# Graph layer, edge pass: source rows gathered once per segment, and three buffers of penalty rows

## The diff under test

The ring of gathered rows is indexed by segment instead of item. GpSimd gathers 392 segments, each once, with 4 indirect DMAs. Where an item needs rows, ScalarE and VectorE compute the slot from the segment's number in a register; VectorE loads one more block of four registers per group for that. GpSimd now waits for each segment's rows itself and counts them in `rows_in`, on which ScalarE waits. When a slot comes free is told by a third table beside the items (the step after the last item that reads the slot); GpSimd loads four of its entries per four segments. The index blocks come in one DMA for four segments, into 16 buffers instead of 2. The penalty rows have three buffers instead of two. The memory map is changed to hold this: the ring is one contiguous region, and buffers of the edge pass and of the experts have moved.

```diff
-CLEARS = 11
+CLEARS = 12
+NPEN = 3
+NI = 16
...
             def load_idx(g):
-                s = item_regs(sp, 0, G * g)
-                if g >= 2:
-                    for n in range(G * (g - 2), G * (g - 1)):
-                        sp.wait_ge(gathered[n % NGS], 64 * (n // NGS) + 64)
-                for i in range(G):
-                    sp.dma_start(idx[g % 2][:, 4 * i:4 * i + 4], io["src_s"][ds(s[i], 1)].rearrange("s p c -> p (s c)")).then_inc(idx_in[g % 2], 16)
+                wait(sp, rows_in, G * (g - NI) + G)
+                wait(sp, idx_in[g % 2], 16 * (g // 2))
+                sp.dma_start(idx[g % NI][:, :].rearrange("p (s c) -> p s c", c=4), io["src_s"][G * g:G * g + G].rearrange("s p c -> p s c")).then_inc(idx_in[g % 2], 16)
...
             def load_pen(g, s):
-                wait(sp, x_dif, g - 1)
+                wait(sp, x_dif, g - NPEN + 1)
...
-            def gather(n):
-
-                g = n // G
-                if n % G == 0:
-                    pool.wait_ge(idx_in[g % 2], 64 * (g // 2) + 64)
-                wait(pool, gathered[n % NGS], 64 * (n // NGS))
-                wait(pool, msg_ready, n - RING + 1)
-                wait(pool, stepped, min(n, STEPS) if n >= RING else 0)
+            def rows_landed(m):
+
+                pool.wait_ge(gathered[m % NGS], 64 * (m // NGS) + 64)
+                pool.sem_inc(rows_in, 1)
+
+            def gather(m, after=None):
+
+                g = m // G
+                if m % G == 0:
+                    pool.wait_ge(idx_in[g % 2], 16 * (g // 2) + 16)
+                if after is not None:
+                    pool.wait_ge(stepped, after & 511)
                 pool.sem_inc(went_on, 1)
                 for c in range(4):
-                    k = 4 * (n % G) + c
-                    pool.indirect_dma_start(slot(n)[:, c, :], None, h_tab, bass.IndirectOffsetOnAxis(ap=idx[g % 2][:, k:k + 1], axis=0)).then_inc(gathered[n % NGS], 16)
+                    k = 4 * (m % G) + c
+                    pool.indirect_dma_start(slot(m)[:, c, :], None, h_tab, bass.IndirectOffsetOnAxis(ap=idx[g % NI][:, k:k + 1], axis=0)).then_inc(gathered[m % NGS], 16)
+                    if c == 2 and m > 0:
+                        rows_landed(m - 1)
...
-            for n in range(RING_B + 4, ITEMS):
-                gather(n)
+            for m in range(RING_B + 4, RING):
+                gather(m)
+            pool.wait_ge(items_ready, 1)
+            for g in range(RING // G, NSG):
+                free = item_regs(pool, 2, G * g, G)
+                for i in range(G):
+                    gather(G * g + i, free[i])
+            rows_landed(NS - 1)
...
-            def keep_asrc(n):
+            def keep_asrc(n, s):
                 i = n % G
-                act.wait_ge(gathered[n % NGS], 64 * (n // NGS) + 64)
+                act.wait_ge(rows_in, (s & 511) + 1)
...
-            def m_msg(n):
+            def m_msg(n, s):
                 g, i = n // G, n % G
                 v.wait_ge(ex_kept, g + 1)
-                v.wait_ge(gathered[n % NGS], 64 * (n // NGS) + 64)
...
+                    if k + G > LM and k - LM < ITEMS:
+                        m0 = max(0, k - LM)
+                        s_msg = item_regs(v, 0, m0)
```

More of the change, by code:

```diff
@@ L53 @@
 RING_B = 7
+RING_AT = NCH * H - (RING - RING_B) * 4 * HR
+RING_END = NCH * H + RING_B * 4 * HR
+NSG = NS // G
+assert NSG * G == NS
+NI = 16
 NGS = 6
@@ L134, in build_program @@
         r1 = sb("r1", [128, T * HO])
-        al = sb("al", [128, NCH * H])
-        items = sb("items", [1, 2 * ITP], I32)
+        al = sb("al", [128, RING_END])
+        items = sb("items", [1, 3 * ITP], I32)
         nid = sb("nid", [128, T])
@@ L144, in build_program, with slot, slot_of @@
         eb, adst = sb("eb", [128, KC]), sb("adst", [128, KC])
-        dst_s = al[:, NCH * H - EP // 256:].bitcast(I16)
+        dst_s = al[:, NCH * H - EP // 256:NCH * H].bitcast(I16)
         gather_mem = ExitStack()
         dst_f = sb("dst_f", [128, NCH], at=gather_mem)
[L150 to L159, removed]
+        gbuf = al[:, NCH * H:RING_END].rearrange("p (c w) -> p c w", w=HR)
+        idx = [sb(f"idx{q}", [128, 4 * G], I32, gather_mem) for q in range(NI)]
+        ring = al[:, RING_AT:RING_END].rearrange("p (j w) -> p j w", w=HR)
+        def slot(m):
+            b = (m + RING - RING_B) % RING
+            return ring[:, 4 * b:4 * b + 4, :]
+        def slot_of(m):
+            return ring[:, ds(((m + (RING - RING_B)) & (RING - 1)) * 4, 4), :]
         consts_in, x_in, wa_in, edges_in, wkv_in = sem("consts_in"), sems("x_in", XC), sem("wa_in"), sem("edges_in"), sem("wkv_in")
@@ L202, in build_program @@
         lastb = early[0:64, 3656:3656 + ITP]
+        lastm = al[0:64, 0:ITP]
         thr = sb("thr", [64, 3], at=mem_a2)
@@ L245, in build_program @@
         iota_n = sb("iota_n", [128, P], at=mem_e)
-        spare = (RING - RING_B) * 4 * HR
+        spare = 0
         apad = [al[:, spare + 896 + 128 * q:spare + 1024 + 128 * q] for q in range(2)]
-        pen = [al[:, spare + 1408 + 129 * q:spare + 1408 + 129 * (q + 1)] for q in range(2)]
+        pen = [al[:, spare + 1408 + 129 * q:spare + 1408 + 129 * (q + 1)] for q in range(2)] + [sb("pen2", [128, 129], at=mem_e)]
         small = [al[:, spare + 128 * n + 32 * (n // 3):spare + 128 * (n + 1) + 32 * (n // 3)] for n in range(6)]
@@ L263, in build_program @@
         ex4 = small[4:6]
-        top = sb("top", [1, H], at=mem_e)
-        dl = sb("dl", [1, 2, H], at=mem_e)
-        fac = sb("fac", [P, H], at=mem_e)
+        top = al[0:1, spare + 800:spare + 800 + H]
+        dl = al[0:1, spare + 816:spare + 816 + 2 * H].rearrange("p (a h) -> p a h", a=2)
+        fac = al[0:P, spare + 840:spare + 840 + H]
         mem_e.close()
@@ L269, in build_program @@
         acc = r1[0:P, 0:T * HO].rearrange("p (t c) -> p t c", t=T)
-        mem_2 = ExitStack()
-        wd = sb("wd", [128, NE, JF * C], at=mem_2)
         mem_d = ExitStack()
+        al2 = sb("al2", [128, 4864], at=mem_d)
+        xg = [sb(f"xg{u}", [128, SROW], at=mem_d) for u in range(2)]
+        xo = [sb(f"xo{u}", [128, SROW], at=mem_d) for u in range(2)]
+        og = [sb(f"og{u}", [128, C], at=mem_d) for u in range(2)]
+        xa = sb("xa", [P, 2, C], at=mem_d)
+        ag = sb("ag", [P, 2, C], at=mem_d)
+        xst2 = sb("xst2", [P, 2, 6], at=mem_d)
+        mvr = sb("mvr", [P, 2, 2], at=mem_d)
+        dn = sb("dn", [P, 2, 2, H], at=mem_d)
         wgt = sb("wgt", [128, JF, 32], at=mem_d)
@@ L278, in build_program @@
         bg = sb("bg", [P, NE], at=mem_d)
-        below_prod = sb("below_prod", [128, 232], at=mem_d)
         w1f = sb("w1f", [128, KC, FF], at=mem_d)
[L281 to L285, removed]
         lg = sb("lg", [P, T, NE], at=mem_d)
-        rt = [al[0:P, T * NE * i:T * NE * (i + 1)] for i in range(5)] + [al[0:P, 8000:8000 + T * NE]]
         rs = [sb(f"rs{i}", [P, 64], at=mem_d) for i in range(4)]
@@ L293, in build_program @@
         sidx = sb("sidx", [P, T], I32, mem_d)
-        xg = [sb(f"xg{u}", [128, SROW], at=mem_d) for u in range(2)]
-        xgn = [al[:, 8400 + C * u:8400 + C * (u + 1)] for u in range(2)]
-        xo = [sb(f"xo{u}", [128, SROW], at=mem_d) for u in range(2)]
         oidx = [sb(f"oidx{u}", [128, 1], I32, mem_d) for u in range(2)]
-        og = [sb(f"og{u}", [128, C], at=mem_d) for u in range(2)]
         mem_d.close()
-        mem_2.close()
+        rt = [al[0:P, T * NE * i:T * NE * (i + 1)] for i in range(6)]
+        xgn = [al[:, 2400 + C * u:2400 + C * (u + 1)] for u in range(2)]
+        wd = al[:, RING_END - NE * JF * C:].rearrange("p (e q) -> p e q", e=NE)
         x2 = r1[0:P, 0:T * HO].rearrange("p (t c) -> p t c", t=T)
[L303 to L306, removed]
+        lgs = al2[:, 4608:4608 + W2T]
+        hT = al2[:, 0:JF * 256].rearrange("p (j n) -> p j n", j=JF)
+        xdT = al2[:, 2048:2048 + KC * 256].rearrange("p (k n) -> p k n", k=KC)
+        bdr = al2[:, 2560:2560 + NE * C]
         node_in = sem("node_in")
@@ L318, in build_program @@
         idx_in, gathered, asrc_kept = sems("idx_in"), sems("gathered", NGS), sem("asrc_kept")
+        rows_in = sem("rows_in")
         tables_in, tables_made, tables_stored, dst_in = sem("tables_in"), sem("tables_made"), sem("tables_stored"), sem("dst_in")
@@ L333, in build_program @@
         prod_ready, zeroed = sem("prod_ready"), sem("zeroed")
-        links_in, pen_in = sems("links_in"), sems("pen_in")
+        links_in, pen_in = sems("links_in"), sems("pen_in", NPEN)
         x_kept, x_local, ends_read, links_made, carry_read, x_dif, x_exp, ex_kept = (
@@ L354, in item_regs @@
         def item_regs(eng, which, first, count=4):
-            top = [NS - 1, T - 1][which]
+            low, top = [(0, NS - 1), (0, T - 1), (1, STEPS)][which]
             return nc.values_load_multi_w_load_instructions(
-                items[0:1, ds(which * ITP + first, count)], engines=[eng.engine], min_val=0, max_val=top,
```

(76 more changed lines are left out.)

## The computation

```
xn = layernorm(x)                                  # 6250 nodes, 256 channels, 8 heads
alpha = sum(h[src]*a_src) + sum(h[dst]*a_dst) + sum(relu(attr @ eW.T + eb) * h[dst])
alpha = where(alpha >= 0, alpha, 0.2 * alpha)      # 200,000 edges, sorted by dst
ex    = exp(alpha - segment_max(alpha, dst)[dst])
out   = segment_sum(h[src] * ex / segment_sum(ex, dst)[dst], dst)
x = x + out + linear_attention_block(xn)
x = x + top1_expert_ffn(layernorm(x))              # 8 experts
```

## The kernel as it stood

| what | before |
|---|---|
| median of the timed runs | 4161.73 us |
| profiled execution, its own time | 4158.91 us |
| its span in the trace | 4157.1 us |
| busy PE / DVE / ACT / POOL | 3517.1 / 2547.6 / 2043.5 / 2185.5 us |
| first and last gather of the edge pass | 310.7 us, 3349.3 us |
| gathers | 1760 |

### One profiled run, no edit

One profiled execution on the slowest core, in us unless ns is written; L12 is line 12 of the kernel. 1 busy time (PEld: TensorE's weight loads), 2 busy tenths in 40 slices (PEclk: granted clock), 3 DMA queues, 4 the chain that ended last, 5 costly groups with the idle time before them and its releaser, 6 DMA issues.

```text
span 4157.1 us, 87425 instructions
## 1 busy us (share of the span) xinstructions
PE 3517.1 (85%) x22054; PEld 2416.0 (58%) x22055; DVE 2547.6 (61%) x6056; ACT 2043.5 (49%) x5653; POOL 2185.5 (53%) x2124
## 2 busy tenths in 40 slices
PE   4788899958888888888888888888888869919999
PEld 3447788835555555555555555555555547808888
DVE  5657655557777777777777777777777754411121
ACT  2312333326666666666666666666666644503232
POOL 3302000047777777777777777777777711151111
PEclk8899999989999999999999999999999989959999
DMA  4631011145555555555555555555555531021110
GB/s 151 199 124 48 28 35 32 33 100 125 135 134 139 136 134 138 136 139 138 138 136 141 141 141 144 140 140 139 138 143 139 143 140 30 27 63 36 34 39 25
DMA packets 352296, 449.23 MB, mean 108 GB/s; under 512 B 170970, under 2 KB 275163, under 8 KB 350456
## 3 DMA queue, kind: packets, MB, share of 16 engines
q0 software_dynamic: 95568, 267.78, 25.6%
q10 hardware_dynamic: 108338, 124.27, 9.8%
q1 hardware_dynamic: 147943, 52.09, 5.2%
HBM read 389.57 MB, written 55.13 MB: 107 GB/s over the span
## 4 chain that ended last, share of the span: by engine, by line
PE 34%; DMA 17%; issue 13%; SPq 13%; POOL 8%; DVE 7%; ACT 4%; ACTq 3%; POOLq 0%; DVEq 0%
SPq L428 9%; DMA al<-h_tab,idx 6%; DMA al<-pen_d 6%; PE bank L1175 5%; PE bank L1187 5%; PE bank L989 4%; POOL al L521 4%; PE bank L1134 4%; PE bank L998 4%; PE bank L1083 3%; SPq L414 3%; PE bank L1024 2%; DMA gbuf<-h_tab,idx 2%; POOL gbuf L521 2%; PE bank L902 1%
## 5 line engine op out<-in xcount | busy, mean ns | idle before, releaser
L521 POOL DMA_INDIRECT al<-h_tab,idx x976 | 1107.1, 1134 | 309.9 <-issue 279.9
L521 POOL DMA_INDIRECT gbuf<-h_tab,idx x784 | 843.5, 1076 | 400.3 <-issue 379.8
L1024 PE MATMUL bank<-oneh_t,hbt 125*128 125x512 bf16 x2640 | 719.7, 413 | 189.0 <-DVE oneh_t L1442 167.4
L746 ACT ACTIVATE enc<-bank,eb 128x512 f32<-128x512 f32 x880 | 554.7, 682 | 299.6 <-issue 192.5
L1449 DVE SCALAR_TENSOR_TENSOR prod<-enc,adst,bank 128x512 f32<-128x512 f32 x880 | 628.6, 734 | 11.9 <-PE bank L1014 11.9
L1083 PE MATMUL bank<-msg,oneh 128*125 128x264 f32 x2352 | 629.2, 414 | 7.3 <-DVE r L1536 3.9
L1083 PEld LDWEIGHTS bank<-msg,oneh 128*125 128x125 f32 x2352 | 473.2, 205 | 160.4 <-issue 47.3
L1024 PEld LDWEIGHTS bank<-oneh_t,hbt 125*128 x2640 | 245.6, 102 | 529.3 <-issue 353.4
L763 ACT ACTIVATE dist<-iota_n,dtile 128x125 f32<-128x125 f32 x1760 | 552.7, 389 | 0.7 <-PE bank L1083 0.5
L1046 PE MATMUL bank<-prod,hsel 128*32 128x128 f32 x7040 | 283.8, 279 | 58.6 <-issue 58.3
L1536 DVE TENSOR_TENSOR r<-r,bank 125x264 f32 x440 | 187.3, 426 | 221.7 <-PE bank L1014 195.1
(11 more groups left out here) (254 smaller groups left out, 5599.7 us busy)
## 6 DMA issues: line engine op xcount, KB each, us to landing
dstb<-dst ACTq DMA_DIRECT2D x440, 125.0 KB
al<-pen_d SPq DMA_DIRECT2D x1760, 4.0 KB
att<-attrx ACTq DMA_DIRECT2D x880, 24.0 KB
al<-h_tab,idx POOLq DMA_INDIRECT x976
link<-links SPq DMA_DIRECT2D x880, 0.2 KB
gbuf<-h_tab,idx POOLq DMA_INDIRECT x784
attrx<-al ACTq DMA_DIRECT2D x8, 1176.0 KB, 12.3
hsplit<-hb POOLq DMA_DIRECT2D x25, 375.0 KB, 5.5
```

What stands on the lines that cost most here:

```text
L521: pool.indirect_dma_start(slot(n)[:, c, :], None, h_tab, bass.IndirectOffsetOnAxis(ap=idx[g % 2][:, k:k + 1], axis=0)).then_inc(gathered[n ...
L746: m = act.activation(enc[n % 2][:, k, :], bank[k][:, :], ACT.Relu, bias=eb[:, k:k + 1])
L1024: pe.matmul(bank[2 + 2 * q + k][:, :], hbt[:, ds(t & (HT - 1), 1), a, k * 128:(k + 1) * 128].rearrange("p t c -> p (t c)"), oneh_t[q][:, : ...
```

## Forecast, written ahead of the run

The prediction took GpSimd's gathers to bound the edge pass: 1190 us at GpSimd's pace plus 1208 us at the floor, 2398 against 2490 us, 92 us less, taken as 108 us. It forecast 4054 us, range 3985 to 4115 us.

## Measured

Change in run time: -2.2%.

The change makes the kernel faster: 4066.41 us (median of four runs, 4064.12 to 4071.87) against 4161.59 us for the kernel before. The ratio is 0.9775, with a 95% interval of 0.9763 to 0.9787. The prediction said 4054 us, with a range of 3985 to 4115 us.

The account below looks back on a forecast made before the run.

Parts of the forecast that it names:

- GpSimd bounds the pass: Edge pass, 1800 to 2600 us: 566 gathers at 1.414 us each fill the stretch; four per item cost 5.66 us.
- the waits for penalty rows: VectorE in the edge pass: loses 62.8 us because SyncE waits 163.2 us for gathers before index loads.
- the saving is cut off at a floor of the step: Edge pass: 192 gathers fewer save at most 271 us; under 1.12 items a segment GpSimd sets the pace, otherwise the floor.
- The cost of a segment on GpSimd: GpSimd's gathers plus an estimated 0.3 us a segment for register loads and counting landed rows: 5.95 us in all.
- How long GpSimd still sets the pace: Early edge pass: some 200 segments at 5.95 us, 1190 us, serve about 212 items.
- The floor: Step of the edge pass without 84.9 us of waits over 141.5 items: 5.06 us, rising to about 5.3 us.
- VectorE's block: VectorE loads a register block per group in the edge pass, adding 0.28 us an item to the floor.
- The sum gave 92 us: Edge pass: 1190 us plus 1208 us is 2398 us, against 2490 us before, 92 us less.
- 16 us of slack: Allowance for ring slack, cheaper GpSimd registers or a lower floor; the forecast gain was taken as 108 us, not 92 us.
- The rest: Later edge pass: the other 228 items go at the floor, 1208 us.
- The pass before: Edge pass of the kernel before: 440 items at 5.66 us each, 2490 us.
- The strongest way to a slower kernel: GpSimd's waits for landed rows or VectorE's computed slots add 0.9 us a segment: about 4210 us; slower by over 0.2%: 0.08.

## Afterwards

### Why the prediction was right in its main cause and right in its time only through errors that offset each other

The main cause of the gain is that GpSimd, which set the pace of the edge pass, issues 1568 gathers in place of 1760. Before, 1412 gathers filled 2000 us, 1.418 us each, with hardly a pause between them longer than the ordinary gap of 0.3 us; after, GpSimd waits 228.7 us of 2000 us for the other engines. With 196 gathers added, the changed kernel took 4127.03 us in place of 4066.41 us; by the ratios to the kernel before, 0.9931 against 0.9775, that is 69% of the gain (each added gather also waited for the one before it). With every fourth gather left out of the kernel before, and nothing else changed, the time fell from 4157.80 us to 4038.34 us. These runs take a gather's instruction and its data away together; that the instruction counts is read from the trace, where the next gather mostly starts 0.3 us after the end of the last one and doesn't wait for its rows.

- **That GpSimd bounds the pass, and that the waits for penalty rows are only how others feel it: right.** VectorE waited 62.8 us of 800 us for penalty rows. A third buffer and earlier index loads in the kernel before removed that wait and brought 0.09%, with an interval that reaches no change (0.9980 to 1.0002). With two buffers again, the changed kernel took 4063.66 us. With the third buffer in the kernel before, VectorE waited longer for TensorE instead (127.2 us of 800 us in place of 73.3 us), and GpSimd still issued 1414 gathers in 2000 us.
- **That the saving is cut off at a floor of the step: right.** 192 gathers at 1.418 us are 272 us, and 95 us came. Leaving out every fourth gather gave 5.36 us an item in the changed kernel and 5.34 us in the one before, whereas the changed kernel itself takes 5.42 us. The changed kernel stands 25 us above that floor (4066.41 us against 4041.26 us), which is what its gathers still cost, and it falls in the first 120 items.
- **The cost of a segment on GpSimd, forecast as 5.95 us: too high.** It was 5.59 us, by an estimate from 2000 us with 1293 gathers: 1369.6 us busy, 350.2 us of gaps, 50.5 us of waits for landed rows, and 0.32 us for each of the 115 gaps that lie inside a wait for the other engines. The forecast took the price of a register block, 1.10 us, from ScalarE; on GpSimd a load took 319 ns (median of 94), one per four segments. Waiting for landed rows took 50.5 us for 323 segments, 0.16 us each. A gather itself took 1.059 us in place of 1.110 us in the same stretch, 0.20 us less a segment.
- **How long GpSimd still sets the pace, forecast as 212 items or 1190 us: too long.** It did so at the start, but only for some 120 items: up to 1540 us the changed kernel got through 121 items, and 126.5 with every fourth gather left out; after that the two ran equally fast. With 5.59 us a segment and 5.36 us an item the floor takes over at 1.04 items a segment, in place of 5.95 / 5.3 = 1.12, and so earlier. The first 212 items took 1150 us.
- **The floor, forecast as 5.06 us and 0.28 us for VectorE's block, together about 5.3 us: the sum nearly held by luck, both parts failed.** Taking the waits off one stretch gave 5.06 us, but the kernel before runs at 5.34 us when GpSimd is relieved. Waits that are removed are followed by others, by the chain of waits here by ScalarE's own sequence (no run took work off ScalarE), so the pace without them came out slower than the subtraction says. VectorE's block, in turn, with all else that the change does to a step, added no more than the 0.02 us between the two floors.
- **How the errors offset each other.** The sum gave 92 us, and 16 us of slack were added. The first 212 items were forecast at 1190 us and took 1150 us, 40 us less. The rest was forecast at 1208 us and took 1230 us, 22 us more. The pass before was taken at 5.66 us an item, from one stretch, where its whole length gave 5.62 us, again 22 us (2490 us against 2468 us). 92 + 40 - 22 - 22 = 88 us, against 87.9 us by the pace of the product and 95 us by the medians. So the sum came close by luck; the slack of 16 us was a guess that nothing bore out.
- **The strongest way to a slower kernel, 0.9 us more for each segment from waits for landed rows or computed slots: it didn't happen.** Three further gathers are issued before GpSimd waits for a segment's rows, and by then the rows had landed or were about to, as the 50.5 us in 2000 us show. The page "DMA: Bandwidth & Descriptors" of the Trainium skill, in its section on the anatomy of one DMA on the path of GpSimd, puts the fixed cost of such a DMA at about 2.0 us and most of it into the completion; the trace of the kernel before agrees as to the completion, with a slow gather whose instruction took 2.40 us and whose rows had landed 4.33 us after its start, 1.93 us after its end.

### What to carry to other kernels

Find the engine that has no idle time but its plain issue gaps in the stretch, and count its instructions: here the other waits of that stretch were its shadow, and removing one of them alone, 62.8 us of 800 us, brought nothing. Before pricing the removal of a bound, measure the next one by leaving a part of the bound engine's work out (every fourth gather here); subtracting visible waits underrated it by 0.28 us an item. Compare the two by stage as well: a bound can be lifted in one part of a pass and hold in another. Take the price of a small instruction from the engine that will run it, and look in the trace whether a doubled instruction is really there twice.

### What the runs showed of the hardware

- A load of a block of four registers took 319 ns on GpSimd and 960 ns on VectorE, and one of four or five 546 ns on ScalarE (medians, changed kernel). In the kernel before, where VectorE loaded two thirds as many blocks, its median was 600 ns.
- Over 1200 to 3200 us the mean granted clock of TensorE was 0.94 before, 0.96 with a third penalty buffer in the kernel before, and 0.99 after. Before, TensorE stood up to 3.1 us at a time for a one-hot tile of VectorE that came late behind penalty rows (44.6 us in 1800 to 2600 us); after, it doesn't. At 2099.89 us, for one, it had stood 2.53 us for such a tile, and from 2100.2 us its granted clock was 0.50, the lower level of 1.2 GHz, where it had been 1.00. The page "TensorE: Matmul & The Clock Gate" of the Trainium skill, in its part on the clock gate, says that TensorE falls to its lower level of 1.2 GHz when it idles, and these rows agree in kind. The clock bought no time here: with a third buffer it rose by 0.02 and the time stayed, and with every fourth gather left out of the kernel before, the clock was 0.97 and the kernel faster than the changed one at 0.99.
- Gathers had the same median before and after (949 and 946 ns), but in 1200 to 3200 us the mean fell from 1.110 us to 1.059 us, and to 1.033 us with the extra gathers. Single ones took up to 2.5 us. What makes a gather long is open.
